# Two of four expert weight loads made to wait for earlier transposes

**Profile.** One profiled execution on the slowest core, in us unless ns is written; L12 is line 12 of the kernel. 1 busy time (PEld: TensorE's weight loads), 2 busy tenths in 40 slices (PEclk: granted clock), 3 DMA queues, 4 the chain that ended last, 5 costly groups with the idle time before them and its releaser, 6 DMA issues.

```text
span 1270.8 us, 43310 instructions
## 1 busy us (share of the span) xinstructions
PE 1184.1 (93%) x19108; PEld 805.5 (63%) x19108; DVE 837.1 (66%) x1472; ACT 641.6 (50%) x942; POOL 760.8 (60%) x720
## 2 busy tenths in 40 slices
PE   4789999999999999999999999999999877679998
PEld 4456667676767676767676767576757555445554
DVE  4658686768676767777777777777777584533437
ACT  4335565656565656464746464656565544423310
POOL 1436676666667665758575757575757465453225
PEclk9799999999999999999999999999999997779999
DMA  8010101010101010110101010102020434037537
GB/s 304 2 43 2 44 8 44 10 52 17 53 17 52 17 44 17 44 42 27 49 20 51 19 52 9 45 16 61 9 64 5 131 91 78 3 107 228 171 119 232
DMA packets 39276, 76.32 MB, mean 60 GB/s; under 512 B 3906, under 2 KB 15540, under 8 KB 39092
## 3 DMA queue, kind: packets, MB, share of 16 engines
q1 hardware_dynamic: 34308, 60.20, 15.1%
q0 software_dynamic: 4784, 13.35, 3.8%
HBM read 56.90 MB, written 16.64 MB: 58 GB/s over the span
## 4 chain that ended last, share of the span: by engine, by line
PE 84%; POOL 5%; DVE 4%; issue 2%; DMA 2%; ACT 2%; another core or an unknown queue 0%; SPq 0%; POOLq 0%; ACTq 0%; DVEq 0%
PE psum L327 54%; PE psum L891 7%; PE psum L1006 7%; PE psum L991 5%; PE psum L909 2%; PE psum L868 2%; PE psum L860 1%; DMA bank<-in_L_attn_Wv 1%; PE psum L936 1%; POOL cT L692 1%; PE psum L876 1%; PE psum L824 1%; POOL w_cross_p L692 1%; DVE xT L1156 1%; POOL bank L1447 1%
## 5 line engine op out<-in xcount | busy, mean ns | idle before, releaser
L1447 POOL TENSOR_TENSOR bank<-prob,bank 128x1200 f16<-128x1200 f32 x128 | 314.8, 2470 | 199.1 <-ACT bank L1101 199.0
L1262 DVE TENSOR_REDUCE c_most<-psum 100x4 f32<-100x1444 f32 x128 | 211.5, 1653 | 14.1 <-PE psum L991 12.0
L327 PE MATMUL psum<-bank,cT 128*128 128x512 f16 (+1 forms) x864 | 198.7, 379 | 0.1
L327 PE MATMUL psum<-cT,bank 128*128 128x361 f16 x1152 | 195.3, 320 | 0.0
L1092 ACT ACTIVATE prob<-psum 128x1200 f32<-128x1200 f32 x128 | 149.8, 1171 | 79.5 <-PE psum L1006 66.9
L1101 ACT ACTIVATE bank<-prob 128x1200 f16<-128x1200 f32 x128 | 151.7, 1198 | 1.4
L327 PEld LDWEIGHTS psum<-cT,bank 128*128 128x128 f16 x1152 | 105.9, 98 | 65.0 <-DVE c_raw L1175 3.3
L1156 DVE TENSOR_TENSOR cv<-psum,cv 128x512 f16<-128x512 f32 x125 | 86.0, 688 | 87.0 <-ACT cv L1083 57.2
L327 PEld LDWEIGHTS psum<-bank,cT 128*128 128x128 f16 (+1 forms) x864 | 85.1, 101 | 88.1 <-issue 4.1
L1083 ACT ACTIVATE cv<-psum 128x512 f16<-128x512 f32 x96 | 57.3, 597 | 150.0 <-PE psum L327 148.4
L1210 DVE SCALAR_TENSOR_TENSOR bank<-psum,b_part,bank 128x361 f16<-128x361 f32 x128 | 74.4, 592 | 80.8 <-ACT bank L1069 80.8
(11 more groups left out here) (235 smaller groups left out, 1936.9 us busy)
## 6 DMA issues: line engine op xcount, KB each, us to landing
c_raw<-in_ctx SPq DMA_DIRECT2D x16, 960.0 KB
ys_scratch<-bank SPq DMA_DIRECT2D x29, 256.0 KB
bank<-in_L_ffn_expert_w SPq DMA_DIRECT2D x7, 1024.0 KB, 6.8
y_kept<-x_scratch SPq DMA_DIRECT2D x14, 256.0 KB, 3.2
x_in<-in_x SPq DMA_DIRECT2D x16, 200.0 KB
x_scratch<-x_out SPq DMA_DIRECT2D x14, 200.0 KB
xn_scratch<-y_kept SPq DMA_DIRECT2D x10, 256.0 KB, 2.8
c_raw<-in_ctx SPq DMA_DIRECT2D x16, 123.0 KB
```

What stands on the lines that cost most here:

```text
L327: last = pe.matmul(out_ap, a(pa), b(pb), start=(i == 0 and j == 0), stop=(i == len(pairs) - 1 and j == 2))
L1262: dve.tensor_reduce(c_most[:, hf], score[0:L, :, 0:HC], AXIS.X, ALU.max).then_inc(max_done, 1)
L1447: pool.tensor_tensor(prob16[o % 2][:, (2 + part) * PT:(3 + part) * PT], prob[:, part], prob16[o % 2][:, part * PT:(part + 1) * PT], ALU.su ...
```

**Old kernel.**

| what | before |
|---|---|
| device time, median of 3 runs | 1262.45 us (1260.8 to 1264.01) |
| the profiled execution (its span; no other time of it is listed) | 1270.8 us |
| TensorE matmul busy | 1184.1 us (93%) |
| VectorE busy | 837.1 us (66%) |
| GpSimd busy | 760.8 us (60%) |
| ScalarE busy | 641.6 us (50%) |
| 1035 to 1050 us: TensorE busy, DMA share | 9.62 of 15 us, 0.70 |
| 1050 to 1065 us: TensorE busy, DMA share | 10.50 of 15 us, 0.77 |
| 1065 to 1080 us: TensorE busy, DMA share | 10.41 of 15 us, 0.03 |
| 1080 to 1095 us: TensorE busy, DMA share | 9.71 of 15 us, 0.14 |

**Reference program.**

```python
x = x + attn(layernorm(x))                 # 16 heads of 32, causal
x = x + xattn(layernorm(x), ctx_768)       # 100 queries against 722 keys
h = layernorm(x)
gates = softmax(h @ gate_w.T + gate_b)     # 8 experts
top_gates, top_idx = top_k(gates, 2)
x = x + sum(top_gates * (h @ expert_w[top_idx].T + expert_b[top_idx]))
```

**Change tried.** In `last_loads`, which SyncE runs, the loads of experts 5 and 6 each get a wait in front: expert 5 for the end of chunk `FW23`, expert 6 for the end of `FW33`. Before, the loads of experts 3, 4, 5 and 6 followed each other without a wait. What SyncE does after them (the wait for `stack_zeroed` and three loads of the expert bias) stays behind them in its order.

```diff
             sp.wait_ge(chunk_out, it.all_before())
             sp.wait_ge(exp_done, 2 * GROUPS * (B - 1))
             for e in range(3, E - 1):
+                if e >= 5:
+                    sp.wait_ge(chunk_out, it.done(f"FW{e - 3}3"))
                 load_expert(sp, e)
             sp.wait_ge(stack_zeroed, 2)
```

**Forecast.** No engine is full; a chain through TensorE, ScalarE, VectorE and GpSimd bounds the kernel. Added waits 0, about 3 us off 1262.45 for the stall possibly going: 1259.5 us predicted, range 1255 to 1265.5.

**After the run.** The edit hardly moved the run time (+0.27%).

| what | before | after |
|---|---|---|
| device time, median of 20 runs each, side by side | 1261.43 us (1259.25 to 1265.15) | 1264.82 us (1260.18 to 1267.85) |
| ratio after / before, 95% interval | | 1.0027 (1.0016 to 1.0037) |
| profiled execution: own time, span | second trace: 1263.41 us, 1261.7 us | 1264.96 us, 1263.2 us |

The change costs 3.4 us, where some 3 us less were forecast. In the timelines the brackets hold an engine's idle time and what ended it; `remote` is a release that the profile finds on no engine of this core, `issue` a wait for nothing that the profile shows.

A forecast was written before the change was run, and what follows sets the result against it.

The forecast's parts named there:

- no reader would wait for the moved loads: Transposes of experts 5 and 6 on TensorE: loads land some 16 and 11 us before use; added waits sum to 0.
- The landings: Moved loads 5 and 6: each, with the queue to itself, lands in about 5.3 us, near 1067 and 1082 us.
- 5.9 us stall of ScalarE before an exponential: ScalarE wait until 1069.03 us, read as late instruction fetches behind loads; its going saves 4.8 us, at somewhat over even chance.
- The rival that was named: Late load 5 inside ScalarE's stall, load 6 before expert 5's transposes: fetches some 4 us later, 1266.5 us; slower by over 0.3%: 0.18.

**Why the prediction was wrong.**

The forecast was 1259.5 us, some 3 us less than before; measured were 3.4 us more (1264.82 against 1261.43 us, side by side).

**That no reader would wait for the moved loads was right.** The transposes of expert 5 began at 1080.71 us and those of expert 6 at 1091.44 us with no wait for a DMA, as forecast. The landings were mis-sized: 5.3 us per load were assumed, and the two moved loads took a median of 11.3 us, the longer one 11.7 us. The slack covered it.

**The step that failed: a 5.9 us stall of ScalarE before an exponential, read from one trace, was taken as part of the usual time of before and put down to the loads, whose traffic was to make instruction fetches late.** About 3 us were taken off for its going away. A second trace of the same kernel has 0.19 us at that place and spans 1261.7 us instead of 1270.8. There was nothing of that size to win there. Nor were the loads its cause: in the very trace in which it stands, no packet of a load and no instruction packet began while ScalarE waited. DMA view of that trace, 1063.1 to 1069.03 us, the only queue listed (packets, MB, share of 16 engines):

```profile
q0 software_dynamic: 162, 0.00, 2.1%
```

These packets are scatters of row numbers. And leaving out loads 5 and 6 altogether made the kernel slower, not faster.

**The rival that was named had the direction and the size, but its mechanism is not borne out.** It said that the loads in their late places would hold up instruction fetches by some 4 us, to 1266.5 us; measured were 1264.82 us. But with both loads left out, so that nothing ran late, the kernel was still 0.25% slower (1.0009 to 1.0041), and with both waits set one expert earlier, which brings both loads part of the way back, 0.31% (1.0011 to 1.0051). A late load is not needed.

**The main cause of the measured outcome** is the scatter of row numbers that GpSimd issues in the same stretch, which the prediction did not mention: the loss is there only beside it. With all 22 scatters left out (every gather then reads row 0), the kernel before took 1254.08 us and the changed one 1253.76 us, against 1260.24 us for the kernel before with them, run beside them (ratios 0.9949 and 0.9948), so that the loss of 0.27% is gone. How the change meets the scatters is read from the traces. Before, load 5 stands right behind load 4, and the first six scatters trickle out beside it: 23 packets in 4 us. With the change SyncE's queue falls quiet after load 4, and the scatters drain in a burst, 145 packets in the same 4 us. TensorE's next results are then signalled late: the maximum over scores starts 10.2 us after the tail product of the batch before instead of 8.3 us, and the next product begins 3.2 us later. Of eight traces of the two kernels and their variants with all the scatters, that stall is in all four in which no load follows load 4 at once, and in none of the four in which load 5 does. Leaving out only the first six scatters in the changed kernel took it away and brought the time to that of before (ratio 1.0000, 0.9990 to 1.0010), of which a part is GpSimd's saved issue time.

That this one stall makes up the 3.4 us is argued, not shown. With load 6 alone late, the kernel was 0.32% slower without it; TensorE stood still later instead, beside a second group of scatters that drained with no load beside them, and the product for the first group of heads began 3 us later all the same.

What stays open: why TensorE falls behind after such a burst. An instruction fetch is the near suspect, since part of TensorE's idle time is put down to no releaser at all (7.2 us in the 70 us from expert 0's first transpose after, 5.5 us before). The Trainium skill ("Runtime: NRT & Kernel Launch", Instruction fetch mechanics) says that each engine's instructions come in blocks of 16 KiB over a DMA queue of its own and that this is mostly hidden; the trace agrees on the block (154 packets, 2.52 MB in the instruction queue of the whole kernel). But the traces speak against the fetch here. From 1054 to 1060 us, in which the late maximum falls, the trace after has no DMA packet of any kind. While TensorE stood still for 5.0 us in the product for the second group of heads (1086.25 to 1091.25 us), no instruction packet began between 1086.4 and 1091.2 us. And the instruction packets of these 70 us took less of the DMA engines after (0.8%) than before (1.3%). The semaphore events of the traces point elsewhere: in the four traces with the late maximum, the signal of its scores is recorded within 0.2 us of a scatter's completion, behind a gap of 1.7 to 3.1 us without any semaphore event; in the four others no gap between 14 and 21 us after expert 0's first transpose is longer than 0.6 us. That completions of scatters hold up TensorE's signals was not tested.

**What to carry to other kernels.**

A stall that shows in one trace is not yet part of the median: when the trace's span lies far off the timed runs, look at a second trace before putting a price on its waits. And before a stall is put down to DMA traffic, ask the DMA view for the stall's own microseconds: here it would have shown that the loads were over. A load off the critical path also sets when other DMA traffic drains; here, spacing the loads out left a gap into which small scattered writes burst. Tiny transfers are to be judged by what stands still beside them, not by their bytes: leaving out 22 scatters of 4-byte rows took 0.5% off this kernel (with every gather reading row 0), in GpSimd's time and in stalls, and that is where the next change should look.

**What the runs showed of the hardware.**

Beside the scatters, the loads of this stretch took about twice the time on the DMA engines, though the scatters are few bytes. DMA view, 1030 to 1110 us, of the kernel before (packets, MB, share of 16 engines; the issue row ends in the median us to landing):

```profile
q1 hardware_dynamic: 2190, 4.26, 31.5%
q8 instruction: 8, 0.13, 1.3%
q0 software_dynamic: 704, 0.01, 0.9%
...
bank<-in_L_ffn_expert_w SPq DMA_DIRECT2D x4, 1024.0 KB, 18.4
```

and of the same kernel without scatters (its software queue holds the first gathers, from later in the window):

```profile
q1 hardware_dynamic: 2190, 4.26, 15.3%
...
q8 instruction: 8, 0.13, 0.7%
...
bank<-in_L_ffn_expert_w SPq DMA_DIRECT2D x4, 1024.0 KB, 9.5
```

The same 2190 packets of the same loads took half the engines' time (15.3% instead of 31.5%), and the median landing fell from 18.4 to 9.5 us. The eight instruction packets took 0.7% instead of 1.3%, or 1.1 instead of 2.1 us each (share x 16 engines x 80 us / 8). In the changed kernel the loads' share is 30.3% with the scatters and 16.0% without, with median landings of 10.9 and 5.4 us; its instruction packets took 0.9% and 0.7%. So with 0.01 MB of scatters beside them, 4 MB of loads cost the DMA engines twice the time. The Trainium skill ("DMA: Bandwidth & Descriptors", Specifications) says that transfers below 512 B are done as read-modify-write; the scattered rows here are of 4 bytes, and no run here shows what happens inside the engines.
